# Attention on one core: softmax denominators from key tiles added in pairs by GpSimd, with six tiles of exponentials and a lag of four

## The chip, the cores and the metric

One core of a Trainium2 chip runs the whole program. The metric is the time of one execution in device microseconds; of several executions the median counts.

## The reference

The program computes a two-layer model on 2048 tokens (2 batches of 1024) with 512 channels: a recurrent time mix, a feed-forward part, an attention, a mixture of experts, each with a layer norm of the sum with its input. The change is in the attention:

```python
qkv = x @ qkv_w.T + qkv_b                      # 16 heads of 32 channels
q, k = _rope(q), _rope(k)
scores = jnp.einsum('bhqd,bhkd->bhqk', q, k) / np.sqrt(D)
# causal mask, softmax over the keys, product with v, output projection
```

For each head and query the result is a sum over the keys of exponential times v (the numerator), divided by the sum of the exponentials (the denominator).

## The kernel before

The work of the attention's inner part (`attend`) is cut into 8 units, each one batch and 4 heads (`HG`). Scores are kept turned: keys on the 128 partitions, 512 queries along the free axis. A unit has 12 steps (`STEPS`): 4 key tiles for the first 512 queries, 8 for the second. The last four steps of each half lie on the diagonal: they use only the queries from the tile on, so 512, 384, 256 and 128 of them. In each step

- TensorE makes the scores of the 4 heads (L1592) in three banks of PSUM (`st`), and between them `pieces` of the row maxima of a later unit (L1131), which VectorE reduces (L1143, L1146) from three other banks;
- ScalarE takes the exponential of each head (L1569) into one slot of `pt`, in SBUF; `pt` has 3 slots, one per step in flight;
- on the diagonal, GpSimd clears the part above it for all four heads (L1552);
- two steps later (`LAG = 2`) TensorE multiplies the slot with v into `num` and with a tile of ones into `den` (`pv`, L1610). Each of the two is eight instructions, which run beside each other in four column groups of 32 and accumulate in PSUM over the steps of a half.

After the last step of a half ScalarE copies `den` and `num` to SBUF (`copy_out`), VectorE inverts the denominator in 4 chunks and multiplies (`invert`, L1633, L1636), and SP stores the result. Each engine goes through its own list in order; the text calls the step whose scores are made the iteration, so that iteration 9 ends with the products of step 7.

SP's list per unit: wait until the unit before is done, then seven loads of 512 KB for the unit after the next (`mx.load`, L1101), then three stores and three loads of expert weights (`NarrowWeights`: L1837, L1825), which GpSimd casts to bf16 on the side (L1831, three per unit, at step 4), then the results and two rows of negated maxima (`load_rows`, L1111), which a transpose at step 9 (`TURN_STEP`, L1156) and ScalarE and VectorE make. Units 6 and 7 load no later unit. After `attend` comes `attend_out`, the output projection with its bias and layer norm.

Of the kernel before, what the change touches and what calls it, by code (L numbers as in the profile page):

```python
# [1418 lines left out]
class OutWeights:  # L1419


    def __init__(self, b):
        self.raw = b.sb("raw", [P, KT, C])
        self.w = b.pair("w", [P, KT, C])
        self.bias = b.sb("bias", [P, C])
        self.loaded, self.bias_loaded = b.sem("loaded"), b.sem("bias_loaded")
        self.hi_ready, self.lo_ready = b.sem("hi_ready"), b.sem("lo_ready")

    def load(self, sp, a):
        sp.dma_start(self.raw[:, :, :], a["outT"].rearrange("(k p) c -> p k c", p=P)).then_inc(self.loaded, DMA)  # L1430
        sp.dma_start(self.bias[:, :], a["out_bias"].partition_broadcast(P)).then_inc(self.bias_loaded, DMA)

    def high(self, act):
        act.wait_ge(self.loaded, DMA)
# [8 lines left out]
def attend(nc, a, o_out, mx, ow):  # L1443
# [7 lines left out]
    NS = len(STEPS)  # L1451
    DIAGS = sum(j >= qc * TT for qc, j in STEPS)
    LAST_PIECES, TURN_STEP, FRONT = 8, 9, 12
    LAG = 2
    PT = LAG + 1
    ST = 3
    DIVIDE_CHUNKS = 4
    CHUNK = TB // DIVIDE_CHUNKS
    DIVIDE_LAST, DIVIDE_FIRST = 2, 7
    assert NS % PT == 0 and NS * HG % ST == 0 and NP % 3 == 0 and QC == 2 and (UNITS - 2) % SLOTS == 0  # L1460
    with Bench(nc, "at_") as b:
        mx.add_slot(b)
# [10 lines left out]
        pv_done, copied = b.sem("pv_done"), b.sem("copied")  # L1473
# [29 lines left out]
        def place(g):  # L1503

            return g // NS, g % NS

        @block.sync
        def _(sp):
            def store(u, qc):
                sp.wait_ge(divided, u * QC + qc + 1)  # L1510
                sp.dma_start(o_out[u * P:(u + 1) * P, qc * TB:(qc + 1) * TB], num_sb[:, qc, :])\
                    .then_inc(o_stored[qc], DMA)

            ow.load(sp, a)
            for u in range(UNITS):
                if u + 2 < UNITS:
                    at_least(sp, pv_done, u * NS)
                    mx.load(sp, u + 2)
                for n in range(PER_UNIT):
# [9 lines left out]
            for n in range(PER_UNIT):  # L1529
                narrow.store(sp, (UNITS - 1) * PER_UNIT + n)  # L1530
            narrow.finish(sp)
            for qc in range(QC):
                sp.wait_ge(o_stored[qc], UNITS * DMA)

        @block.gpsimd
        def _(pool):
            pool.memset(ones[:, :], 1.0).then_inc(ones_small_set, 1)
            pool.wait_ge(ones_small_set, 1)
            mx.set_ones(pool, SLOTS - 1)

            for u in range(UNITS):
                for s in range(NS):
                    if s == TT:
                        for n in range(PER_UNIT):
                            narrow.narrow(pool, u * PER_UNIT + n)
                    if diag(s) is None:
                        continue
                    pool.wait_ge(exp_done, (u * NS + s + 1) * HG)
                    part = pt[:, s % PT, :, diag(s):diag(s) + P]
                    alone(pool)  # L1550

                    pool.affine_select(out=part, in_=part, compare_op=ALU.is_ge, fill=0.0, base=0,  # L1552
                                       pattern=[[0, HG], [1, P]], channel_multiplier=-1).then_inc(masked, 1)

        @block.scalar
        def _(act):
            def copy_out(u, qc):
                act.wait_ge(pv_done, u * NS + ENDS[qc] + 1)
                at_least(act, o_stored[qc], u * DMA)
                act.activation(den_sb[:, qc, :], den[:, :], ACT.Copy).then_inc(copied, 1)  # L1560
                act.activation(num_sb[:, qc, :], num[:, :], ACT.Copy).then_inc(copied, 1)  # L1561

            def exps(u, s):
                off = diag(s) or 0

                at_least(act, pv_done, u * NS + s - LAG)
                for h in range(HG):
                    act.wait_ge(scores_done, (u * NS + s) * HG + h + 1)
                    act.activation(pt[:, s % PT, h, off:TB], st[(s * HG + h) % ST][:, off:TB], ACT.Exp,  # L1569
                                   scale=SCALE).then_inc(exp_done, 1)  # L1570

            for g in range(UNITS * NS):
                u, s = place(g)
                exps(u, s)
                if g >= LAG and place(g - LAG)[1] in ENDS:
                    ended, at = place(g - LAG)
                    copy_out(ended, ENDS.index(at))
                if s == TURN_STEP and u + 1 < UNITS:
                    mx.negate_high(act, u + 1)
            copy_out(UNITS - 1, QC - 1)  # L1580
            ow.high(act)

        @block.tensor
        def _(pe):
# [13 lines left out]
            def pv(u, s):  # L1598
                qc, kt = STEPS[s]
                off = diag(s) or 0  # L1600
                pe.wait_ge(exp_done, (u * NS + s + 1) * HG)
                if diag(s) is not None:
                    pe.wait_ge(masked, u * DIAGS + diags(s) + 1)
                if kt == 0:
                    at_least(pe, copied, (u * QC + qc) * 2)
                first, last = kt == 0, s in ENDS
                for out, lhs in ((num, None), (den, ones)):
                    for h in range(HG):
                        rows = slice(h * HD, (h + 1) * HD)
                        mm = pe.matmul(out[rows, off:TB], vv[u % SLOTS][:, kt, rows] if lhs is None else lhs[:, :],  # L1610
                                       pt[:, s % PT, h, off:TB], start=first, stop=last, skip_group_check=True)
                mm.then_inc(pv_done, 1)

            pe.wait_ge(ones_small_set, 1)
# [10 lines left out]
            for g in range(UNITS * NS - LAG, UNITS * NS):  # L1625
                pv(*place(g))

        @block.vector
        def _(dve):
            def invert(u, qc, chunk):  # L1630
                cols = slice(chunk * CHUNK, (chunk + 1) * CHUNK)
                dve.wait_ge(copied, (u * QC + qc + 1) * 2)
                dve.reciprocal(den_sb[:, qc, cols], den_sb[:, qc, cols]).then_inc(inverted, 1)  # L1633
                if chunk == DIVIDE_CHUNKS - 1:
                    dve.wait_ge(inverted, (u * QC + qc + 1) * DIVIDE_CHUNKS)
                    dve.tensor_tensor(num_sb[:, qc, :], num_sb[:, qc, :], den_sb[:, qc, :], ALU.mult).then_inc(divided, 1)  # L1636

            for g in range(UNITS * NS):
                u, s = place(g)
# [16 lines left out]
def attend_out(nc, a, src, dst, o_in, ow):  # L1656

    with Bench(nc, "ao_") as b:
        w, bias = ow.w, ow.bias
# [9 lines left out]
        def _(sp):  # L1669
# [8 lines left out]
                             .rearrange("(k p) t -> p k t", p=P)).then_inc(o_loaded, DMA)  # L1678

            load_o(0)  # L1680
            ln.load(sp, 0)
            load_o(1)
            ln.load(sp, 1)
# [51 lines left out]
        def _(dve):  # L1735
# [6 lines left out]
            def add(i):  # L1742
                for t in range(TT):
                    if t == 0:
                        dve.wait_ge(ow.bias_loaded, DMA)
# [979 lines left out]
```

## Time and profile before

| | |
|---|---|
| median of 3 runs | 1767.76 us (1767.13 to 1769.95) |
| the profiled execution | 1771.97 us, span 1770.3 us |
| TensorE (PE) busy | 1505.0 us, 85% of the span |
| VectorE (DVE) busy | 1051.4 us, 59% |
| ScalarE (ACT) busy | 570.4 us, 32% |
| GpSimd (POOL) busy | 513.4 us, 29% |

The profile is one execution recorded by the hardware. Busy times are of the whole program; the attention's inner part runs from about 1033 to 1380 us of the span. PEld is TensorE's loading of weights, which overlaps its products; SPq is SP's queue of DMA issues. Times in the rows are microseconds from the start of the span. In a row of the list in order of time the first number is the start, the second the time to the end of the last of the instructions joined in it (xN), and the bracket holds the idle time before and what ended it.

### The profile page before, as it was taken

What the parts mean: (1) busy time and instruction counts of PE and PEld (TensorE: products, weight loads), DVE (VectorE), ACT (ScalarE), POOL (GpSimd) and SP (SyncE); (2) the same over time, 40 slices, a digit from 0 to 9 for tenths busy, and PEclk for the clock granted to TensorE, in tenths of its full rate; (3) what the DMA queues carried; (4) which work ended last, traced back from release to release, by engine and by line L of the source; (5) the groups of instructions that cost most, each with busy time, mean ns of one, the idle gap of its engine ahead of it and who ended that gap; (6) DMA issues with size and microseconds to landing.
All of it is one profiled execution on the core that took longest, in us unless ns stands there. A gap on an engine that the chain in (4) does not pass through costs nothing. (4 is left out here: it accounts for less than half of the span.)

```text
span 1770.3 us, 22657 instructions
## 1 busy us (share of the span) xinstructions
PE 1505.0 (85%) x7632; PEld 1086.3 (61%) x7632; DVE 1051.4 (59%) x1889; ACT 570.4 (32%) x1011; POOL 513.4 (29%) x399
## 2 busy tenths in 40 slices
PE   6889648889999999999599979999998557888774
PEld 5678526668788788888477744444443435665442
DVE  6898848874554554551332767777772673574435
ACT  4232132351341341340221145555555203322333
POOL 0332328851340340340232221222222011005550
PEclk9999869999999999999799989999999787999997
DMA  5101062120430430320557764666622447522225
GB/s 190 47 25 48 24 238 92 60 72 0 143 100 19 141 96 24 109 81 12 190 177 223 234 183 121 191 187 181 174 96 95 164 152 274 196 72 72 79 75 199
DMA packets 103914, 214.97 MB, mean 121 GB/s; under 512 B 9040, under 2 KB 35024, under 8 KB 103696
## 3 DMA queue, kind: packets, MB, share of 16 engines
q1 hardware_dynamic: 100080, 203.57, 35.5%
q0 software_dynamic: 3744, 10.23, 1.8%
q8 instruction: 53, 0.87, 0.2%
q14 instruction: 37, 0.30, 0.1%
HBM read 153.34 MB, written 60.16 MB: 121 GB/s over the span
## 5 line engine op out<-in xcount | busy, mean ns | idle before, releaser
L788 POOL TENSOR_TENSOR ff_w_lo<-ff_raw,ff_w_hi 128x1024 fp32r<-128x1024 f32 x64 | 165.9, 2593 | 180.0 <-ACT ff_w_hi L830 180.0
L1569 ACT ACTIVATE at_pt<-at_st 128x512 f32<-128x512 f32 (+3 forms) x384 | 164.3, 497 | 146.2 <-PE at_st L1592 145.2
L1009 DVE TENSOR_TENSOR ff_h_lo<-ff_hf,ff_h_hi 128x512 f32 (+1 forms) x64 | 142.0, 2218 | 62.8 <-ACT ff_h_hi L847 62.8
L97 PE MATMUL ff_gate<-ff_x_hi,ff_w_lo 128*128 128x512 f32 x256 | 104.3, 407 | 17.7 <-issue 11.9
L1592 PE MATMUL at_st<-mx_qp,mx_kp 98*128 98x512 f32 (+3 forms) x288 | 103.5, 391 | 17.3 <-ACT at_pt L1569 9.4
L98 PE MATMUL ff_gate<-ff_x_lo,ff_w_hi 128*128 128x512 f32 x256 | 103.2, 403 | 0.0
L99 PE MATMUL ff_gate<-ff_x_hi,ff_w_hi 128*128 128x512 f32 x256 | 103.0, 402 | 0.0
L97 PE MATMUL ff_dn<-ff_down_hi,ff_h_lo 128*128 128x512 f32 x256 | 100.3, 392 | 0.1
L1592 PEld LDWEIGHTS at_st<-mx_qp,mx_kp 98*128 98x128 f32 x288 | 53.9, 194 | 74.6 <-issue 42.7
L99 PE MATMUL ff_dn<-ff_down_hi,ff_h_hi 128*128 128x512 f32 x256 | 99.7, 389 | 0.0
L97 PE MATMUL ff_up<-ff_x_hi,ff_w_lo 128*128 128x512 f32 x256 | 99.6, 389 | 0.0
L99 PE MATMUL ff_up<-ff_x_hi,ff_w_hi 128*128 128x512 f32 x256 | 99.6, 389 | 0.0
L98 PE MATMUL ff_dn<-ff_down_lo,ff_h_hi 128*128 128x512 f32 x256 | 99.6, 389 | 0.0
L98 PE MATMUL ff_up<-ff_x_lo,ff_w_hi 128*128 128x512 f32 x256 | 99.6, 389 | 0.0
L830 ACT ACTIVATE ff_w_hi<-ff_raw 128x1024 fp32r<-128x1024 f32 x64 | 67.8, 1059 | 98.2 <-PE ff_up L99 83.9
L1143 DVE CUSTOM_DVE_ANT_0 mx_mx<-mx_mx,mx_mask 128x256 f32<-128x256 f32 (+3 forms) x172 | 83.0, 489 | 24.4 <-PE mx_mx L1131 23.2
L1005 DVE SCALAR_TENSOR_TENSOR ff_hf<-ff_up,ff_sc,ff_hf 128x512 f32<-128x512 f32 x64 | 47.9, 748 | 82.3 <-PE ff_up L99 75.8
L1552 POOL TENSOR_SCALAR_AFFINE_SELECT at_pt<-at_pt 128x512 f32<-128x512 f32 x64 | 40.4, 635 | 159.6 <-ACT at_pt L1569 159.6
L1146 DVE TENSOR_REDUCE mx_tops<-mx_mx 128x1 f32<-128x512 f32 x100 | 68.7, 687 | 24.5 <-PE mx_mx L1131 24.4
L1610 PE MATMUL at_den<-at_pt,at_ones 128*32 128x512 f32 (+3 forms) x768 | 81.7, 498 | 0.0
L1131 PE MATMUL mx_mx<-mx_kp,mx_qp 96*128 96x512 f32 (+1 forms) x208 | 75.0, 368 | 5.5 <-ACT mx_neg_hi L1161 2.4
L1633 DVE RECIPROCAL at_den_sb<-at_den_sb 128x128 f32<-128x128 f32 x64 | 59.1, 936 | 34.1 <-ACT at_num_sb L1561 34.1
(356 smaller groups left out, 3692.7 us busy)
## 6 DMA issues: line engine op xcount, KB each, us to landing
ff_raw<-in_Wug SPq DMA_DIRECT2D x64, 512.0 KB, 3.6
at_raw<-in_expert_gu SPq DMA_DIRECT2D x16, 704.0 KB, 11.6
mx_qp<-q_hi SPq DMA_DIRECT2D x12, 512.0 KB, 5.6
mx_kp<-k_hi SPq DMA_DIRECT2D x12, 512.0 KB, 10.5
at_raw<-in_expert_d SPq DMA_DIRECT2D x8, 768.0 KB, 13.6
expert_gu_bf<-at_cast SPq DMA_DIRECT2D x16, 352.0 KB, 11.5
ex_e_gu<-expert_gu_bf SPq DMA_DIRECT2D x8, 704.0 KB, 8.3
tm_raw_x<-in_xT SPq DMA_DIRECT2D x4, 1024.0 KB, 6.4
```

Of the source, the lines that this page charges most:

```text
L97: pe.matmul(out, cut_l(ll), cut_r(rh), start=first, stop=False, **kw)
L98: pe.matmul(out, cut_l(lh), cut_r(rl), start=False, stop=False, **kw)
L99: return pe.matmul(out, cut_l(lh), cut_r(rh), start=False, stop=last, **kw)
L788: pool.tensor_tensor(w[j][1][:, :, :, :], raw[:, j], f32(w[j][0][:, :, :, :]), ALU.subtract)\
L830: act.activation(w[j][0][:, :, :, :], raw[:, j], ACT.Copy).then_inc(w_hi_ready, 1)
L1009: dve.tensor_tensor(h_lo[:, bass.ds(n + j, 1), :], hf[:, j:j + 1, :], f32(h_hi[:, bass.ds(n + j, 1), :]), ALU.subtract).then_inc(h_lo_read ...
L1131: pe.matmul(bank[:, 0:hi - lo], self.qp[j][0:R_MAX, h, qt * P:(qt + 1) * P], self.kp[j][0:R_MAX, h, lo:hi], start=True, stop=True).then_in ...
L1143: dve.tensor_tensor_reduce(piece, piece, self.mask[:, TB - (hi - lo):], 1.0, -3e38, ALU.add, ALU.max, out)\
L1146: dve.reduce_max(out, piece, AX.X).then_inc(self.piece_read, 1)
L1569: act.activation(pt[:, s % PT, h, off:TB], st[(s * HG + h) % ST][:, off:TB], ACT.Exp, scale=SCALE).then_inc(exp_done, 1)
L1592: pe.matmul(st[(s * HG + h) % ST][:, off:TB], kp[j][0:ROWS, h, kt * P:(kt + 1) * P], qp[j][0:ROWS, h, qc * TB + off:(qc + 1) * TB], start= ...
L1610: mm = pe.matmul(out[rows, off:TB], vv[u % SLOTS][:, kt, rows] if lhs is None else lhs[:, :], pt[:, s % PT, h, off:TB], start=first, stop= ...
```

## The change

The exponentials of two neighbouring key tiles are added by GpSimd, in place, into the slot of the first; the product with ones runs once per such pair, two steps after the addition's place, four after the second tile's scores (`DEN_LAG = 4`). The numerator keeps one product per tile and its lag of two. `pt` has six slots. The denominator is copied out on its own (`den_out`), two iterations after the numerator, into one buffer in place of two, and VectorE's division moves two steps (first half of the queries: one). SBUF for the three slots comes from the expert weights' buffers (3 to 2 each) and from the bias of the output projection, which is loaded in `attend_out`. GpSimd casts two pieces of weights at step 5 and one at step 11; SP's stores and loads of them change places.

```diff
-    LAG = 2
-    PT = LAG + 1
+    LAG, DEN_LAG = 2, 4
+    PT = DEN_LAG + 2
-    DIVIDE_LAST, DIVIDE_FIRST = 2, 7
+    DIVIDE_LAST, DIVIDE_FIRST = 4, 8
-        num_sb, den_sb = b.sb("num_sb", [P, QC, TB]), b.sb("den_sb", [P, QC, TB])
+        num_sb, den_sb = b.sb("num_sb", [P, QC, TB]), b.sb("den_sb", [P, TB])
...
         @block.sync
...
                 if u + 2 < UNITS:
-                    at_least(sp, pv_done, u * NS)
+                    at_least(sp, num_done, u * NS)
                     mx.load(sp, u + 2)
-                for n in range(PER_UNIT):
-                    if u:
-                        narrow.store(sp, (u - 1) * PER_UNIT + n)
-                    narrow.load(sp, u * PER_UNIT + n)
+                n = u * PER_UNIT
+                if u:
+                    narrow.store(sp, n - 1)
+                narrow.load(sp, n)
+                narrow.load(sp, n + 1)
                 if u:
                     store(u - 1, 1)
+                narrow.store(sp, n)
+                narrow.store(sp, n + 1)
+                narrow.load(sp, n + 2)
...
         @block.gpsimd
...
+            def add_pair(u, s):
+                off = diag(s) or 0
+                pool.wait_ge(num_done, u * NS + s)
+                pool.wait_ge(exp_done, (u * NS + s + 1) * HG)
+                pool.wait_ge(masked, u * DIAGS + diags(s + 1))
+                into = pt[:, (s - 1) % PT, :, off:TB]
+                pool.tensor_tensor(into, into, pt[:, s % PT, :, off:TB], ALU.add).then_inc(summed, 1)
+
+            for g in range(UNITS * NS):
+                u, s = place(g)
+                mask(u, s)
+                if g >= LAG and (g - LAG) % 2:
+                    add_pair(*place(g - LAG))
+                if s == TT + 1:
+                    for n in range(PER_UNIT - 1):
+                        narrow.narrow(pool, u * PER_UNIT + n)
+                if s == NS - 1:
+                    narrow.narrow(pool, (u + 1) * PER_UNIT - 1)
+            add_pair(UNITS - 1, NS - 1)
...
         @block.scalar
...
+            def den_out(u, qc):
+                act.wait_ge(pv_done, (u * NS + ENDS[qc] + 1) // 2)
+                at_least(act, divided, u * QC + qc)
+                act.activation(den_sb[:, :], den[:, :], ACT.Copy).then_inc(den_copied, 1)
...
         @block.tensor
...
+            def denominator(u, s):
+                qc, kt = STEPS[s]
+                off = diag(s - 1) or 0
+                pe.wait_ge(summed, (u * NS + s + 1) // 2)
+                if kt == 1:
+                    at_least(pe, den_copied, u * QC + qc)
+                for h in range(HG):
+                    mm = pe.matmul(den[h * HD:(h + 1) * HD, off:TB], ones[:, :], pt[:, (s - 1) % PT, h, off:TB],
+                                   start=kt == 1, stop=s in ENDS, skip_group_check=True)
                 mm.then_inc(pv_done, 1)
...
                 if g >= LAG:
-                    pv(*place(g - LAG))
+                    numerator(*place(g - LAG))
+                if g >= DEN_LAG and (g - DEN_LAG) % 2:
+                    denominator(*place(g - DEN_LAG))
...
 class NarrowWeights:
-    BUFFERS = 3
+    BUFFERS = 2
```

## Rows read from the trace of the kernel before

**Rows 1.** Stretches: length, busy PE, PEld, DVE, ACT, POOL (instructions), clock, DMA, GB/s.

```profile
1120.00:1163.00 43.00, 40.58 (x293) 20.49 (x292) 33.85 (x96) 22.92 (x54) 9.18 (x12) 1.00 0.64 183
...
1206.00:1249.00 43.00, 41.03 (x287) 20.35 (x287) 32.47 (x91) 22.08 (x52) 9.16 (x11) 0.96 0.62 175
```

**Rows 2.** In order of time, TensorE, around the start of a unit.

```profile
1154.51 1.04 PE L1610 MATMUL at_den<-at_pt,at_ones 128*32 128x512 f32 x8
1155.49 0.28 PE L1156 MATMUL mx_mx<-mx_ident,mx_tops 128*32 128x128 f32 x1
...
1159.58 1.04 PE L1610 MATMUL at_den<-at_pt,at_ones 128*32 128x512 f32 x8
1160.56 0.33 PE L1592 MATMUL at_st<-at_qp,at_kp 98*128 98x128 f32 x1
...
1164.07 0.83 PE L1610 MATMUL at_den<-at_pt,at_ones 128*32 128x384 f32 x8
1164.83 0.50 PE L1592 MATMUL at_st<-mx_qp,mx_kp 98*128 98x512 f32 x1
...
1167.19 0.61 PE L1610 MATMUL at_den<-at_pt,at_ones 128*32 128x256 f32 x8
1167.73 0.44 PE L1592 MATMUL at_st<-mx_qp,mx_kp 98*128 98x384 f32 x1
...
1169.75 0.40 PE L1610 MATMUL at_den<-at_pt,at_ones 128*32 128x128 f32 x8
1170.08 0.38 PE L1592 MATMUL at_st<-mx_qp,mx_kp 98*128 98x256 f32 x1
...
1299.90 0.40 PE L1610 MATMUL at_den<-at_pt,at_ones 128*32 128x128 f32 x8
```

**Rows 3.** In order of time, SP's queue: the first of seven loads.

```profile
1085.58 0.33 SPq L1101 DMA_DIRECT2D mx_qp<-q_hi  x1
...
1170.21 0.33 SPq L1101 DMA_DIRECT2D at_qp<-q_hi  x1
...
1258.05 0.33 SPq L1101 DMA_DIRECT2D mx_qp<-q_hi  x1
```

**Rows 4.** In order of time, GpSimd: casts of units 1 and 5.

```profile
1107.67 1.36 POOL L1831 CAST at_cast<-at_raw 128x1408 bf16<-128x1408 f32 x1 [16.12 <-DMA at_raw<-in_expert_gu]
1110.25 1.36 POOL L1831 CAST at_cast<-at_raw 128x1408 bf16<-128x1408 f32 x1 [1.22 <-DMA at_raw<-in_expert_gu]
...
1280.16 1.36 POOL L1831 CAST at_cast<-at_raw 128x1408 bf16<-128x1408 f32 x1 [16.13 <-DMA at_raw<-in_expert_gu]
```

**Rows 5.** Waits from 1033 to 1374: us in total, times, longest.

```profile
POOL at_cast L1831 <- DMA at_raw<-in_expert_gu: 96.5, 12, 16.6
```

**Rows 6.** Groups by line: busy us, mean ns of one, idle before.

```profile
L788 POOL TENSOR_TENSOR ff_w_lo<-ff_raw,ff_w_hi 128x1024 fp32r<-128x1024 f32 x64 | 165.9, 2593 | 180.0 <-ACT ff_w_hi L830 180.0
...
L1266 POOL TENSOR_TENSOR qkv_part_lo<-qkv_whole,qkv_part_hi 128x512 fp32r<-128x512 f32 x32 | 41.2, 1288 | 112.0 <-ACT qkv_part_hi L1295 112.0
...
L1636 DVE TENSOR_TENSOR at_num_sb<-at_num_sb,at_den_sb 128x512 f32<-128x512 f32 x16 | 11.1, 692 | 0.5
```

**Rows 7.** In order of time, a GpSimd and a VectorE instruction that overlap.

```profile
499.16 2.40 POOL L788 TENSOR_TENSOR ff_w_lo<-ff_raw,ff_w_hi 128x1024 fp32r<-128x1024 f32 x1 [3.04 <-ACT ff_w_hi L830]
499.73 2.38 DVE L1009 TENSOR_TENSOR ff_h_lo<-ff_hf,ff_h_hi 128x512 f32 x1 [0.93 <-ACT ff_h_hi L847]
```

**Rows 8.** Stretches of TensorE: length, busy (instructions), granted clock, DMA share, GB/s.

```profile
1374.00:1376.00 2.00, 0.00 (x0) 0.78 0.00 0
```

**Rows 9.** In order of time, TensorE, start of the output projection.

```profile
1390.26 0.77 PE L97 MATMUL ao_bank<-ow_w_hi,ao_o_lo 128*128 128x512 f32 x1 [17.86 <-DVE ao_o_lo L1739]
...
1395.52 0.43 PE L97 MATMUL ao_bank<-ow_w_hi,ao_o_lo 128*128 128x512 f32 x1
```

**Rows 10.** In order of time, the end of the attention's inner part.

```profile
1370.12 0.64 POOL L1552 TENSOR_SCALAR_AFFINE_SELECT at_pt<-at_pt 128x512 f32<-128x512 f32 x1 [2.12 <-ACT at_pt L1569]
...
1372.48 0.60 ACT L1560 ACTIVATE at_den_sb<-at_den 128x512 f32<-128x512 f32 x1 [2.48 <-PE at_den L1610]
...
1378.11 0.92 SPq L1837 DMA_DIRECT2D expert_gu_bf<-at_cast  x2
```

More of the change, by code:

```diff
@@ L1424, in __init__ @@
         self.w = b.pair("w", [P, KT, C])
-        self.bias = b.sb("bias", [P, C])
-        self.loaded, self.bias_loaded = b.sem("loaded"), b.sem("bias_loaded")
+        self.loaded = b.sem("loaded")
         self.hi_ready, self.lo_ready = b.sem("hi_ready"), b.sem("lo_ready")
@@ L1505, in place, with pairs_before @@
             return g // NS, g % NS
+        def pairs_before(g):
+            return max(g, 0) // 2
         @block.sync
@@ L1528, in _ @@
             store(UNITS - 1, 1)
-            for n in range(PER_UNIT):
-                narrow.store(sp, (UNITS - 1) * PER_UNIT + n)
+            narrow.store(sp, UNITS * PER_UNIT - 1)
             narrow.finish(sp)
@@ L1539, in _, with mask @@
             mx.set_ones(pool, SLOTS - 1)
[L1541 to L1553, printed above, removed]
+            def mask(u, s):
+                if diag(s) is None:
+                    return
+                pool.wait_ge(exp_done, (u * NS + s + 1) * HG)
+                part = pt[:, s % PT, :, diag(s):diag(s) + P]
+                alone(pool)
+                pool.affine_select(out=part, in_=part, compare_op=ALU.is_ge, fill=0.0, base=0,
+                                   pattern=[[0, HG], [1, P]], channel_multiplier=-1).then_inc(masked, 1)
@@ L1574, in _ @@
                 exps(u, s)
-                if g >= LAG and place(g - LAG)[1] in ENDS:
-                    ended, at = place(g - LAG)
-                    copy_out(ended, ENDS.index(at))
+                for back, out in ((LAG, num_out), (DEN_LAG, den_out)):
+                    if g >= back and place(g - back)[1] in ENDS:
+                        ended, at = place(g - back)
+                        out(ended, ENDS.index(at))
                 if s == TURN_STEP and u + 1 < UNITS:
                     mx.negate_high(act, u + 1)
-            copy_out(UNITS - 1, QC - 1)
+            num_out(UNITS - 1, QC - 1)
+            den_out(UNITS - 1, QC - 1)
             ow.high(act)
@@ L1596, in scores, with numerator @@
                         mx.piece(pe, of, of % SLOTS, of // SLOTS, n)
-            def pv(u, s):
+            def numerator(u, s):
                 qc, kt = STEPS[s]
@@ L1604, in pv @@
                 if kt == 0:
[L1605 to L1611, printed above, removed]
+                    at_least(pe, num_copied, u * QC + qc)
+                for h in range(HG):
+                    rows = slice(h * HD, (h + 1) * HD)
+                    mm = pe.matmul(num[rows, off:TB], vv[u % SLOTS][:, kt, rows], pt[:, s % PT, h, off:TB],
+                                   start=kt == 0, stop=s in ENDS, skip_group_check=True)
+                mm.then_inc(num_done, 1)
+            def denominator(u, s):
[4 more added lines that the diff above has]
+                    at_least(pe, den_copied, u * QC + qc)
+                for h in range(HG):
+                    mm = pe.matmul(den[h * HD:(h + 1) * HD, off:TB], ones[:, :], pt[:, (s - 1) % PT, h, off:TB],
+                                   start=kt == 1, stop=s in ENDS, skip_group_check=True)
                 mm.then_inc(pv_done, 1)
@@ L1621, in _ @@
                 if g >= LAG:
-                    pv(*place(g - LAG))
+                    numerator(*place(g - LAG))
+                if g >= DEN_LAG and (g - DEN_LAG) % 2:
+                    denominator(*place(g - DEN_LAG))
                 if s == TURN_STEP and u + 1 < UNITS:
                     mx.turn(pe, u + 1)
-            for g in range(UNITS * NS - LAG, UNITS * NS):
-                pv(*place(g))
+            for g in range(UNITS * NS, UNITS * NS + DEN_LAG):
+                if g - LAG < UNITS * NS:
+                    numerator(*place(g - LAG))
+                if (g - DEN_LAG) % 2:
+                    denominator(*place(g - DEN_LAG))
         @block.vector
@@ L1631, in invert @@
                 cols = slice(chunk * CHUNK, (chunk + 1) * CHUNK)
[L1632 to L1633 removed]
+                dve.wait_ge(den_copied, u * QC + qc + 1)
+                if chunk == DIVIDE_CHUNKS - 1:
+                    dve.wait_ge(num_copied, u * QC + qc + 1)
+                dve.reciprocal(den_sb[:, cols], den_sb[:, cols]).then_inc(inverted, 1)
                 if chunk == DIVIDE_CHUNKS - 1:
                     dve.wait_ge(inverted, (u * QC + qc + 1) * DIVIDE_CHUNKS)
[L1636 removed]
+                    dve.tensor_tensor(num_sb[:, qc, :], num_sb[:, qc, :], den_sb[:, :], ALU.mult).then_inc(divided, 1)
             for g in range(UNITS * NS):
@@ L1658, in attend_out @@
     with Bench(nc, "ao_") as b:
-        w, bias = ow.w, ow.bias
+        w, bias = ow.w, b.sb("bias", [P, C])
+        bias_loaded = b.sem("bias_loaded")
         raw_o = b.sb("raw_o", [P, 2, KT, TB])
@@ L1680, in _ @@
             load_o(0)
+            sp.dma_start(bias[:, :], a["out_bias"].partition_broadcast(P)).then_inc(bias_loaded, DMA)
             ln.load(sp, 0)
```

18 lines of the change are left out of this document (10 added, 8 removed).

## The prediction, written before the result

> **What bounds the kernel now.** I read the page first, then the attention stage alone, because the change touches nothing else of weight. In the table of stretches a unit of this stage (one batch, four heads) takes some 43 us, TensorE is busy for 40.6 of them, VectorE for 33.9, GpSimd for 9.2, and the granted clock is full or, in one stretch of the two shown, 0.96 [rows 1]. So TensorE sets the pace and GpSimd looks free. The list of TensorE in order of time then shows one unit's end and the next one's start: each iteration is scores (with pieces of the row maxima between them), then a product for the numerator, then one for the denominator [rows 2]. Next I read SP's own list, for the moment at which each unit issues the loads of the unit after next (call it T): 1085.58, 1170.21 two units on, 1258.05 another two on; the fifth cycle ends 0.46 us after the denominator product of 1299.90, as the first began 0.46 us after its own [rows 2, 3]. That is 42.3 us a cycle for the first two and the fifth, 43.9 for the two between, 214.8 for five. Last come GpSimd's list and the waits: the casts of the expert weights start 22.1 us after T in the first of the five units, 22.1 in the last (21.6 to 22.6 over the five), and before them GpSimd waits for the load, 96.5 us in all [rows 3 to 5]. That wait costs nothing today: only four masks stand behind it, and none is wanted before iteration 10.
>
> **What the change removes.** A denominator product over 512 columns holds TensorE until the next group starts: 0.98 us (1159.58 to 1160.56); over 384 columns 0.76, 256 columns 0.54, 128 columns 0.33 [rows 2]. A unit has steps of 512 (six), 384, 256 and 128 (two each): 5.88 + 1.52 + 1.08 + 0.66 = 9.14 us. After it, six pairs take the width of their first step: four of 512 and two of 256, 3.92 + 1.08 = 5.00 us. So 4.1 us go per unit, 33 us in eight. This is certain work on the engine that sets the pace; it would be a gain of that size if everything that TensorE now waits for were early enough.
>
> **What it adds on GpSimd.** Six additions per unit over 4 x 384, 4 x 128, 4 x 512, 4 x 512, 4 x 384 and 4 x 128 elements of a partition. No row shows one; the nearest are the same operation over 512 elements (1.29 us) and 1024 (2.59 mean, 2.40 in most, as in the one shown) [rows 6, 7]. From 1.29 and 2.40 the step is 2.17 ns an element: 4.6 us for 2048, 3.5 for 1536, 1.3 for 512. Below, the one-input cast of 1408 elements in 1.36 us [rows 4] would make it 2.0; above, four of the 512 rows, 5.2. I take 4.6, as it is the same operation on the same engine. Per unit 18.8 us join the 9.2, and GpSimd has room for them in 43. The question is when.
>
> **Where the additions stand in GpSimd's queue.** The order per iteration is mask, addition of the pair that ended two iterations ago, and in iteration 5 two casts; the third cast is in iteration 11. The addition for steps 4 and 5 is in iteration 7, so it stands behind both casts. The casts wait for loads that SP issues behind the seven loads of T, as before. First load: T + 22.1. The second started its cast 2.58 us later in the rows [rows 4], with one store of 352 KB ahead of its 704 KB; that store now comes later, so I give it two thirds, 1.7: T + 23.8. Cast 1.36: T + 25.2. Addition 4.6: T + 29.8. When does TensorE want it? The denominator of iteration 9 started at 1154.51 in the unit whose T was 42.3 before 1170.21, that is 1127.9: T + 26.6. Ahead of it then ran denominators of steps 0 to 6 (5.55 us), now those of four pairs, the two last of the unit before among them (two of 512, two of 256: 3.04 us), and T itself is 0.33 earlier, as it no longer follows the denominator of step 11: T + 24.4. So TensorE stands for about 5.4 us in iteration 9, in each of the five units that load for a later one. Behind the waiting product stand scores of iteration 10, so ScalarE and VectorE run dry too.
>
> **The cycle that follows.** From that product on TensorE is in order again. In the rows from 1154.51 to 1169.75 it took 15.24 us to the point where numerator 11 was done; less denominators 8, 9 and 10 (0.98, 0.76, 0.54), plus the pair's that comes into iteration 11 (0.98): 13.9 us, and 0.1 more until SP issues (1170.08 to 1170.21) [rows 2, 3]. The next addition (iteration 9, behind two masks of 0.64 and 4.6 long) ends at T + 35.7 and is in time. New cycle: 29.8 + 13.9 + 0.1 = 43.8 us against 43.0 on average. The saving is used up by the wait, and a little more.
>
> **The clock on top.** At the stage's end TensorE fell idle at about 1372.4 (the copy that waited for it starts at 1372.48); in 1374 to 1376 the granted clock averaged 0.78, and after the idle time the first matmul, at 1390.26, took 0.77 us, one at 1395.52 took 0.43: 5.3 us at 1.2 GHz in place of 2.4 [rows 8 to 10]. A stall of 5.4 us should end at 1.2 GHz as well. What it costs: nothing at least, half of 5.3, 2.6, at most. The two cycles of 43.9 with a clock below 1 cost 1.6 over the others [rows 1, 3]. I take 2.0, between these, since part of iteration 10 waits for ScalarE and VectorE anyway. Cycle 45.8; five cycles 229.0 less 214.8: **+14.2 us**.
>
> **The other units.** Unit 0 has its weights early (no loads for a later unit stand behind). Up to T of unit 1 it loses denominators 0 to 11 (9.14) and runs four pairs (three of 512, one of 256: 3.48): **-5.7**. Unit 6: -4.1, but there the addition of iteration 7 meets the division of the unit before on VectorE; ScalarE's copy of the denominator now waits for that division, since there is one buffer for it, and the exponentials of step 8 stand behind the copy. I give it 2.0 of the addition's 4.6 (the bounds are 0 and 4.6): **-2.1**. Unit 7 up to its last mask: denominators 0 to 8 went (7.51) and five pairs came (three of 512, two of 256: 4.02): **-3.5**. Then the tail: after the last mask, which ended at 1370.76, the copy began 1.7 us later [rows 10]. Now an addition of 3.5, a cast of 1.5 (1536 columns, by the 1.36 for 1408), an addition of 1.3 and a product of 0.54 lie in between: 6.8, so 5.1 more; two stores of weights fewer at the end give back 0.9 [rows 10]: **+4.2**. Two edits I cost at nothing. SP now waits for each pair of casts in mid-unit, with the third weight load and the two rows of maxima behind it; but the casts end at T + 25.2, and the maxima are turned only at 1155.49, T + 27.6 [rows 2]. If the casts came later than that, the rows would be late by as much, with three iterations before they are wanted. The bias load moves into the next stage, behind its first load and ahead of the layer norm's; TensorE starts there at 1390.26 and the bias is added after its first tile [rows 9]. Without that cover it would cost its own transfer, 256 KB.
>
> Sum: 14.2 - 5.7 - 2.1 - 3.5 + 4.2 = +7.1 us on a profiled execution of 1771.97 us (span 1770.3). That execution lies 4.2 above the median of the three runs, 1767.76, to which I add the difference: **1775 us**.
>
> **Rivals.** (1) *The wait, but no loss of clock*: five cycles of 43.8, +4.2 in place of +14.2: -2.9, 1765. For it: in three of five cycles no clock was lost. Against it: none of them held a stall of 5 us. (2) *The additions are in time, the saving stays*: -5.7 - 5 x 4.1 - 4.1 - 3.5 + 4.2 = -29.6, 1738. It is decided by the second load: its cast would have to end by T + 24.4 - 4.6, so it must land by T + 18.4. Against it stand five of five units at 21.6 or later for the load ahead; for it only that GpSimd is free otherwise. Were the addition 2.0 instead of 4.6, the stall would be 2.8 and the cycle 41.2 before any clock, 1752. (3) *The division is held by the additions in every unit*: VectorE's two-input operation over 512 columns takes 0.69 alone [rows 6], but 2.38 where it started 0.57 us into one of GpSimd's, ending 0.55 after it [rows 7]. The division of a unit's first half now falls where the addition of iteration 11 (3.5 us) runs; VectorE's next maxima are late by up to that, three banks of PSUM hide about half: 1.7 to 3.4 a unit over five, +8.5 to +17, 1783 to 1792. The Trainium skill (SBUF — State Buffer, "Who interferes with whom") states it as a rule, that a VectorE instruction with two inputs in SBUF contends with a GpSimd one that reads SBUF. By that rule the division never overlaps an addition; the trace agrees in the pair of rows just named, 2.38 against 0.69.
>
> **Chances.** Forecast 0.54 (1768 to 1782 by the bounds of addition and clock), (1) 0.18, (2) 0.12, (3) 0.16. A measurement of this kernel tells 0.2%, 3.5 us, from no change. Slower: most of the forecast and all of (3), 0.62. Same: the forecast's low end and half of (1), 0.18. Faster: (2) and the rest of (1), 0.20. The range reaches from inside (1) with the shorter addition, 1756, to the upper end of (3), 1790, and leaves out (2) and little else.
>
> **What would show it.** In the changed profile: denominator products halved in number; casts still starting 22 us after T, each addition of 2048 elements near 4.6 us and the first of them right behind the second cast; TensorE waiting some 5 us per unit for it, in iteration 9, with a granted clock of a half behind it; units 0, 6 and 7 shorter. If the additions run ahead of the casts' loads, or the loads land before T + 18, the prediction is wrong towards (2); if additions take 2 us, half way there.

## The result and the profile after

The changed kernel takes 1792.2 us (median of 6 runs, 1787.3 to 1797.9) against 1768.2 us of the kernel before beside it: ratio 1.0135, 95% interval 1.0116 to 1.0155. It is slower by 24 us, where +7 was expected; the time lies 2 us above the range. The profiled execution took 1794.9 us, its span 1793.2.

First the stretches from one T to the next (T as in the prediction, the first of a unit's seven loads), units 2 and 3 (columns as in [rows 1]):

```profile
1135.17:1183.99 48.82, 42.24 (x245) 21.46 (x241) 34.97 (x93) 22.96 (x53) 27.90 (x17) 0.83 0.56 156
1183.99:1231.66 47.67, 39.58 (x245) 19.74 (x241) 34.53 (x93) 22.89 (x53) 27.88 (x17) 0.89 0.60 160
```

TensorE makes fewer products (245 instructions, before 293 in 43 us), and the four units still take 48.2 us on average in place of 43.1, at granted clocks of 0.83 to 0.89 in place of 0.96 to 1.00. SP's first of seven loads, in order of time (to be set beside [rows 3]; the other two came at 1135.17 and 1231.66):

```profile
1086.58 0.32 SPq L1101 DMA_DIRECT2D mx_qp<-q_hi  x1
...
1183.99 0.33 SPq L1101 DMA_DIRECT2D at_qp<-q_hi  x1
...
1279.20 0.32 SPq L1101 DMA_DIRECT2D mx_qp<-q_hi  x1
```

The four cycles take 48.6, 48.8, 47.7 and 47.5 us. GpSimd in order of time, unit 2, whose T is 1135.17 (to be set beside [rows 4]):

```profile
1157.11 1.36 POOL L1880 CAST at_cast<-at_raw 128x1408 bf16<-128x1408 f32 x1 [11.50 <-DMA at_raw<-in_expert_gu]
1158.83 1.36 POOL L1880 CAST at_cast<-at_raw 128x1408 bf16<-128x1408 f32 x1 [0.37 <-ACT at_pt L1597]
1160.16 4.49 POOL L1563 TENSOR_TENSOR at_pt<-at_pt 128x2048 f32<-128x2048 f32 x1
...
1175.80 3.44 POOL L1563 TENSOR_TENSOR at_pt<-at_pt 128x1536 f32<-128x1536 f32 x1
```

The casts start at T + 21.9 and + 23.7, and the addition of steps 4 and 5 (addition 5 below) ends at T + 29.5. TensorE, same unit: the sum that waits for it, and what came after (four rows of many):

```profile
1164.70 1.94 PE L1650 MATMUL at_den<-at_pt,at_ones 128*32 128x512 f32 x8 [5.18 <-POOL at_pt L1563]
...
1170.30 1.94 PE L1638 MATMUL at_num<-at_pt,at_vv 128*32 128x512 f32 x8
...
1176.92 1.93 PE L1650 MATMUL at_den<-at_pt,at_ones 128*32 128x512 f32 x8
...
1183.75 1.04 PE L1650 MATMUL at_den<-at_pt,at_ones 128*32 128x512 f32 x8
```

It waited 5.18 us (4.8 to 5.5 in the five units), and groups that take 1.04 at the full clock take 1.94 until 1178.8. The granted clock was half from 1163.0 to 1180.0, for 17 us; in units 1, 3, 4 and 5 it was half for 13, 10, 10 and 10 us. VectorE beside the addition of 1175.80, and its products of the division that start between 1080 and 1330 (the second view: instructions of one line with shortest, median and longest ns, first and last start):

```profile
1177.52 2.27 DVE L1683 TENSOR_TENSOR at_num_sb<-at_num_sb,at_den_sb 128x512 f32<-128x512 f32 x1
```

```profile
L1683 DVE TENSOR_TENSOR at_num_sb<-at_num_sb,at_den_sb x11: 691/2096/2293, 1080.7 to 1321.0; 128x512 f32<-128x512 f32 x11
```

The product started 1.72 us into the addition and ended 0.55 us behind it. Before, it took 0.69 each time [rows 6]. Of these 11, the six for the first half of a unit's queries take 2.10 to 2.29; the five for the second half still take 0.69, because addition 5 comes too late to meet them. In units 3, 4 and 5 TensorE then stands 1.1 us for the maximum behind the held product, in unit 1 0.4, and in unit 2, where the clock is half until after the product, not at all. Unit 3:

```profile
1228.40 0.49 PE L1131 MATMUL mx_mx<-at_kp,at_qp 96*128 96x512 f32 x1 [1.12 <-DVE mx_tops L1143]
```

Last, the waits for an addition from 1085 to 1330, of TensorE's loading of weights and of its products:

```profile
PEld at_den L1650 <- POOL at_pt L1563: 30.3, 5, 6.4
PE at_den L1650 <- POOL at_pt L1563: 25.8, 5, 5.5
```

### The profile page after: what moved, and what is told of

Read it like the earlier page. It is cut to its first block and busy times, and to the rows that moved or that the text cites. A ratio compares the mean times of both kernels' runs of the same rounds, so it can differ in the third digit from the quotient of the medians.

```text
span 1793.2 us, 22118 instructions
## 1 busy us (share of the span) xinstructions
PE 1497.8 (84%) x7248; PEld 1083.0 (60%) x7248; DVE 1066.0 (59%) x1889; ACT 572.3 (32%) x1011; POOL 664.4 (37%) x447
## 5 line engine op out<-in xcount | busy, mean ns | idle before, releaser
L1563 POOL TENSOR_TENSOR at_pt<-at_pt 128x1536 f32<-128x1536 f32 (+2 forms) x48 | 148.4, 3098 | 2.9 <-PE at_num L1638 2.8
L97 PE MATMUL ff_gate<-ff_x_hi,ff_w_lo 128*128 128x512 f32 x256 | 104.4, 408 | 17.4 <-issue 12.0
L1131 PE MATMUL mx_mx<-mx_kp,mx_qp 96*128 96x512 f32 (+1 forms) x208 | 80.1, 392 | 5.4 <-DVE mx_tops L1143 2.6
L1266 POOL TENSOR_TENSOR qkv_part_lo<-qkv_whole,qkv_part_hi 128x512 fp32r<-128x512 f32 x32 | 41.2, 1287 | 114.8 <-ACT qkv_part_hi L1295 114.8
```

The lines of the kernel that those rows point to most:

```text
L97: pe.matmul(out, cut_l(ll), cut_r(rh), start=first, stop=False, **kw)
L1131: pe.matmul(bank[:, 0:hi - lo], self.qp[j][0:R_MAX, h, qt * P:(qt + 1) * P], self.kp[j][0:R_MAX, h, lo:hi], start=True, stop=True).then_in ...
L1563: pool.tensor_tensor(into, into, pt[:, s % PT, :, off:TB], ALU.add).then_inc(summed, 1)
```

## The experiments

Each is an edit of the changed kernel, or of an earlier experiment where that is said; "u" is a unit and "s" an iteration. Ratios are to the kernel before, run beside it.

**e1, the casts later.** `if s == TT + 1` becomes `if s == TT + 5`, so that additions 5 and 7 stand ahead of the casts.

> The two casts of a unit move from iteration 5 to iteration 9, behind the addition for steps 6 and 7; nothing else changes. Theory A (the addition for steps 4 and 5 stands behind casts that wait for a load 24 us into the unit; TensorE idles some 5 us and then runs at half clock for 12 to 15 us): the wait in iteration 9 goes and the low clock with it, the five cycles of 47.5 to 48.8 us fall to 40 to 42, the time to 1750 to 1762. Rival B (GpSimd's additions are too slow wherever the casts stand): TensorE still waits for additions, 1785 to 1795. Rival C (VectorE's division, held by the additions, sets the longer cycle): the cycle falls by 2 us or less, 1780 or more.

1815.1 us, 1.0253 (1.0235 to 1.0272): the expectation missed. SP waits in its order for the late casts and asks for the next unit's rows behind them; the waits show a new one at each unit's start:

```profile
PE at_st L1622 <- DMA mx_qp<-mx_neg_lo: 19.0, 5, 7.9
```

The old wait is all but gone (TensorE's weight loads wait 1.5 us in place of 30.3 for an addition), but as the edit made another transfer late, the time does not tell what that wait was worth.

**e2, the weights asked for first.** SP issues the weights' transfers ahead of the seven loads.

```diff
-                if u + 2 < UNITS:
-                    at_least(sp, num_done, u * NS)
-                    mx.load(sp, u + 2)
...
                 narrow.load(sp, n)
                 narrow.load(sp, n + 1)
+                if u + 2 < UNITS:
+                    at_least(sp, num_done, u * NS)
+                    mx.load(sp, u + 2)
```

> SP issues the store and the two loads of expert weights ahead of the seven loads for the unit after next; GpSimd's order stays as in the changed kernel, casts in iteration 5. Theory A: the loads land within 10 us of the unit's start, the casts run at once in iteration 5 and the addition behind them starts when numerator 4 is done; time 1745 to 1760, as with the casts moved. Rival B: 1785 to 1795. Rival C: 1780 or more. If the seven loads, now some 4 us later, are late for the row maxima of iterations 10 and 11, TensorE waits there for DMA instead.

1767.2 us, 0.9986 (0.9970 to 1.0003): 26 us less than the changed kernel. Addition 5 of unit 2 runs from 1140.06 to 1144.65 and its sum at 1150.44 waits for nothing. So the late casts were the stall. But at the full clock 3.0 of the 4.1 us a unit are still missing: units 1 and 2 take 41.2 us, before 42.3 (units 3 and 4: 44.3 and 43.7 at clocks of 0.88 and 0.92). TensorE's two longest idle times in unit 2, and the two products of VectorE beside them:

```profile
1146.43 0.50 PE L1622 MATMUL at_st<-at_qp,at_kp 98*128 98x512 f32 x1 [1.70 <-ACT at_pt L1597]
...
1163.07 0.49 PE L1131 MATMUL mx_mx<-mx_kp,mx_qp 96*128 96x512 f32 x1 [1.12 <-DVE mx_tops L1143]
```

```profile
1143.38 1.82 DVE L1683 TENSOR_TENSOR at_num_sb<-at_num_sb,at_den_sb 128x512 f32<-128x512 f32 x1
...
1160.64 2.11 DVE L1683 TENSOR_TENSOR at_num_sb<-at_num_sb,at_den_sb 128x512 f32<-128x512 f32 x1
```

Both products now lie under an addition, two holds a unit where the changed kernel has one. Behind the first stands ScalarE's copy of the denominator, with the exponentials behind it; behind the second a maximum.

**e3, TensorE kept busy.** 20 matmuls, their results unused, fill the wait of iteration 9 in units 1 to 5.

```diff
+                if s == TURN_STEP and 0 < u < UNITS - 2:
+                    pe.wait_ge(mx.piece_read, (u + 2) * NP)
+                    for _ in range(20):
+                        pe.matmul(mx.bank[1][:, :], ...)
```

> The changed kernel with 20 more score-shaped matmuls (98 rows, 512 columns, result not used) in iteration 9 of units 1 to 5, ahead of the denominator product that waits: work is added, and it fills the wait. By theory A's second half (the low clock after the wait costs 4 to 5 us a unit, the wait itself is paid anyway) the granted clock stays full and the time falls by 18 to 25 us to 1767 to 1775, although 100 matmuls more are run. If the low clock cost only the 2 us a unit of the prediction: 1780 to 1784. If the clock is not what lengthens the cycle (rival C): 1790 to 1797.

1788.5 us, 1.0092 (1.0066 to 1.0118). The 1767 to 1775 of the first theory missed; the time lies between those of its two rivals. Unit 2 now lost almost no clock (0.97 from T to T) and took 46.3 us; from the end of addition 5 (1162.98) to the next T (1179.14) it was 16.2 us, not 13.9. In it:

```profile
1163.22 1.06 PE L1650 MATMUL at_den<-at_pt,at_ones 128*32 128x512 f32 x8
...
1175.88 0.50 PE L1131 MATMUL mx_mx<-mx_kp,mx_qp 96*128 96x512 f32 x1 [1.11 <-DVE mx_tops L1143]
```

```profile
1173.45 2.11 DVE L1688 TENSOR_TENSOR at_num_sb<-at_num_sb,at_den_sb 128x512 f32<-128x512 f32 x1
```

**e4, no additions.** The `add_pair` calls and the waits for `summed` are gone: the denominator sums every other tile only.

> The additions are left out, so the denominator sums only every other key tile; the casts stay in iteration 5 and the product with ones still runs once per pair. Theory A: casts that come late hold nothing that TensorE wants before iteration 10, so the whole saving shows: 1735 to 1748. Rival: if the casts or the new waits on ScalarE and SP alone hold the unit, 1760 or more.

1741.8 us, 0.9833 (0.9793 to 0.9872), as expected: without additions the saving stays, so the other edits of the change (two weight buffers, one buffer for the denominator, the bias load) cost little.

**e5, e6, e7, no product under an addition.** In e2, in the changed kernel and in e3, the product becomes an operation of equal length (0.75 us) with one input. The multiplication by the inverse is left out.

```diff
-   dve.tensor_tensor(num_sb[:, qc, :], num_sb[:, qc, :], den_sb[:, :], ALU.mult).then_inc(divided, 1)
+   dve.reciprocal(num_sb[:, qc, 0:96], num_sb[:, qc, 0:96]).then_inc(divided, 1)
```

> The kernel of e2 (weights asked for first, additions not late), with VectorE's last step of the division, a product that reads two tensors in SBUF (0.69 us alone, 1.8 to 2.1 us under an addition of GpSimd's), replaced by a reciprocal of 96 columns, one SBUF input and about 0.7 us; this leaves the multiplication by the inverse out. Theory D (the product is held until GpSimd's addition ends, and ScalarE's copy of the denominator and TensorE's maxima wait behind it): of e2's 41.2 a unit 1.5 to 2.5 go, in six units, so 1750 to 1759 us, and no instruction of VectorE's over 1.1 us. Theory C (what is left of the additions' cost in e2 is the clock alone): 1764 to 1769 us.

> The changed kernel with the same replacement. Here the additions are late as well. Theory D: of the 18 to 19 us from the end of the late addition to the next unit, 1.4 to 2 go (the product of 2.1 us becomes 0.7), so 1778 to 1785 us, cycles of 46 to 47. Theory C: the hold lies beside the low clock's longer matmuls and costs nothing by itself: 1789 to 1793 us.

> The changed kernel with the 20 filler matmuls in the wait, as in e3, and the product replaced as well. If the low clock and the held product together are what the chain behind the late addition took beyond the 13.9 us of the kernel before, the chain is back at 14 to 15 us, the units that keep their clock take 43.8 to 45.0 us, and the time is 1773 to 1781 us (e3's 1788.5 less 1.4 to 2 in six units, since e3 kept its clock in some units only). If something else lies in the chain, 1785 to 1789 us.

e5: 1745.1 us, 0.9844 (0.9825 to 0.9862), 25 us less than e2 by the ratios and a little better than forecast. All 16 of the replaced operations take 0.752 to 0.755 us, under an addition or not. Unit 2's idle time in iteration 8 falls from 1.70 to 0.62 and the one of 1.12 is gone:

```profile
1143.33 0.50 PE L1622 MATMUL at_st<-at_qp,at_kp 98*128 98x512 f32 x1 [0.62 <-ACT at_pt L1597]
```

e6: 1789.7 us, 1.0096 (1.0077 to 1.0115). By the ratios that is 7 us less than the changed kernel, by the medians less those of the kernel before beside them 5 (19.0 against 24.0); the time itself missed theory D's range and lies at the lower end of theory C's; the two intervals just part (1.0115 and 1.0116). e7: 1779.4 us, 1.0038 (1.0027 to 1.0049), inside it. The stretch from the end of addition 5 to the next T, mean of units 1 to 4: changed kernel 18.6, e3 16.6, e6 17.4, e7 15.0 us. These means mix clocks: the filler kept the full clock behind the addition in units 2 and 4 alone. Six of the stretches, with the granted clock third from the end of each row (changed kernel units 2 and 3, e6 units 2 and 3, e3 and e7 unit 2):

```profile
1164.65:1183.99 19.34, 18.79 (x89) 9.80 (x93) 14.83 (x38) 6.67 (x17) 12.87 (x8) 0.60 0.04 15
1213.60:1231.66 18.06, 16.07 (x89) 8.07 (x93) 14.39 (x38) 6.60 (x17) 12.86 (x9) 0.79 0.05 18
1163.10:1179.55 16.45, 15.60 (x89) 8.07 (x93) 13.03 (x38) 6.61 (x17) 12.39 (x9) 0.79 0.05 18
1209.22:1228.56 19.34, 18.78 (x89) 9.81 (x93) 13.37 (x38) 6.67 (x17) 12.40 (x9) 0.60 0.05 17
1162.98:1179.14 16.16, 13.80 (x91) 6.89 (x93) 14.04 (x38) 6.53 (x17) 12.83 (x9) 1.00 0.05 18
1160.15:1174.75 14.60, 13.30 (x89) 6.89 (x93) 12.67 (x38) 6.54 (x17) 12.38 (x8) 1.00 0.06 20
```

At the full clock the held product is worth 1.5 us and at 0.79 1.6; at 0.60 both kernels take 19.34.

**e8, the reciprocals elsewhere** (e2 with `DIVIDE_LAST, DIVIDE_FIRST = (4, 4, 5, 5), (8, 8, 9, 10)`).

> The kernel of e2, nothing left out, with the division's four reciprocals put at other steps (4, 4, 5, 5 for the second half in place of 4 to 7, and 8, 8, 9, 10 for the first half in place of 8 to 11), so that both products should fall between two of GpSimd's additions. Theory D: the products take 0.7 us and the time is that of e5 within 4 us, 1748 to 1760, faster than the kernel before. Theory C: 1764 to 1770. If the earlier reciprocals hold the maxima up instead, 1768 to 1775.

1763.1 us, 0.9948 (0.9933 to 0.9963): the median product is back at 0.692 us, yet only 7 of e5's 25 us came: TensorE's waits for maxima grew (14.7 us from 1085 to 1300, in e2 8.2, in e5 2.2). That is the mechanism of the third case, though the time lies below its range.

**e9, the product on GpSimd** (e2 with the product ahead of addition 5 and behind the cast of iteration 11), **e10 and e11, the start.** 30 unused matmuls in TensorE's wait ahead of unit 0, in the changed kernel (e10) and in e9 (e11).

```diff
+            def product(u, qc):
+                pool.wait_ge(num_copied, u * QC + qc + 1)
+                pool.wait_ge(inverted, (u * QC + qc + 1) * DIVIDE_CHUNKS)
+                pool.tensor_tensor(num_sb[:, qc, :], num_sb[:, qc, :], den_sb[:, :], ALU.mult).then_inc(divided, 1)
...
+                if u and s == TT + LAG + 1:
+                    product(u - 1, 1)
```

> The kernel of e2, nothing left out, with the division's product moved from VectorE to GpSimd itself: ahead of addition 5 for the second half and behind the cast of iteration 11 for the first. It can no longer meet an addition, and VectorE's reciprocals stay where they were (e8 moved them and TensorE waited for the maxima). GpSimd gets 16 products of 512 columns, 1.3 us each by its addition of the same size; addition 5 then ends at about 1149 in place of 1144.7, its product runs at 1150.4, so nothing should wait. Theory D (the hold of VectorE's product by an addition is what e2 had left): near e5, 1745 to 1754 us, faster than the kernel before by about 1%. If moving the product only moves the wait (addition 5 late, or ScalarE's copy of the denominator behind it): 1760 to 1770.

> The changed kernel with 30 filler matmuls (results not used) in TensorE's 8.1 us wait ahead of unit 0, 0.24 us each at the full clock, so some 7.3 us of it. In the changed kernel unit 0 ran at the half clock from 1035 to 1046.5 and kept only about 1 us of the 5.7 that its removed products should have given. If that clock is why: the first of seven loads of unit 1 comes 3.5 to 5.5 us earlier after the stage's start, and the time is 1786 to 1789 us. If the gain of unit 0 goes to something else (ScalarE's exponentials, the maxima): no change, 1791 to 1793.

> The kernel of e9 with the filler matmuls of e10 ahead of unit 0. If both theories hold, 3.5 to 5.5 us below e9: 1740 to 1750 us. If the clock at the start costs nothing, as e9.

e9: 1764.9 us, 0.9965 (0.9945 to 0.9985), and e11 1766.6, 0.9966 (0.9948 to 0.9984). Both missed the theory's range and did as its alternative said. The copy now waits for GpSimd's product instead, 2.32 us in unit 2:

```profile
1145.49 0.60 ACT L1596 ACTIVATE at_den_sb<-at_den 128x512 f32<-128x512 f32 x1 [2.32 <-POOL at_num_sb L1559]
```

e10: 1792.3 us, 1.0133 (1.0111 to 1.0155), no change. Stretches of TensorE in unit 0 (columns as in [rows 8]), changed kernel and e10:

```profile
1035.00:1041.00 6.00, 5.83 (x17) 0.50 1.02 233
1041.00:1047.00 6.00, 6.00 (x21) 0.50 1.04 215
```

```profile
1041.00:1047.00 6.00, 5.62 (x27) 1.00 1.03 205
```

With the clock full, unit 0 (first scores to T of unit 1) took 47.1 us in place of 51.4; in the changed kernels without this filler it took 49.8 to 57.8, e4 without additions among them, at granted clocks of 0.71 to 0.85. But the filler ended 2 us late, and the four cycles behind it took 2.2 us more (units 3 and 4 49.6 and 49.3 us, at 0.83 in place of 0.89). The clock explains unit 0; the time did not get better by it.

**e12 and e13** meant to put the copy behind the product, in e2 and e9, but left the order as it was (ahead of the exponentials of iteration 8 is behind those of iteration 7).

> The kernel of e2, nothing left out, with one instruction of ScalarE moved: the copy of the first half's denominator, which waits for the second half's product, stands ahead of the exponentials of iteration 8 in place of behind those of iteration 7, where it fills an idle time of 0.8 us and the product is done. The products stay on VectorE and are still held (1.8 to 2.1 us). If the hold costs mainly by way of this copy (theory D1: the exponentials behind it come 1 to 2 us late, TensorE idles and its clock falls), most of the 22 us between e2 and e5 go: 1745 to 1757 us. If it costs mainly by way of the maxima that VectorE finds late (theory D2), 1760 to 1768.

> The kernel of e9 (products on GpSimd, where no addition can hold them) with the same copy moved. In e9 the copy waited 13.9 us in six times for GpSimd's product, TensorE idled 1.3 us behind the exponentials and the clock fell in every unit. D1: with both gone it is near e5, 1743 to 1752 us. D2: VectorE has no held product here, so as D1; a time of 1758 to 1766 as e9's would say that neither place is the cause and that the additions cost in another way.

They repeat e2 (1.0001, 0.9986 to 1.0017) and e9 (0.9981, 0.9962 to 1.0000), and say how far two measurements of one order differ: 0.15 and 0.16%.

**e14 and e15** move it: `den_out(u, 0)` behind the exponentials of iteration 8, in e2 and in e9. **e16** is e15 with `product(u - 1, 1)` behind `add_pair` in place of ahead of it.

> e12 and e13 put the copy into the same place of ScalarE's order as before (ahead of the exponentials of iteration 8 is behind those of iteration 7), so they repeat e2 and e9. Here the copy of the first half's denominator stands behind the exponentials of iteration 8; the rest is e2, products on VectorE and held. In e2 and e12 TensorE idles 1.70 us in iteration 8 where e5 idles 0.62, and 1.12 us in iteration 11 for a maximum behind the other held product where e5 idles nothing: 1.1 and 1.1 of the 2.4 us by which their units differ. So this takes 1.1 to 1.7 of each unit: units at the full clock of 39.5 to 40.2 us in place of 41.2, the idle of iteration 8 gone, 1755 to 1763 us, or 0.5 to 0.9% below e2. If the idle time stays, the copy was not what held the exponentials: 1766 to 1772.

> The same move in the kernel of e9 (products on GpSimd): neither the exponentials nor the maxima wait for a held product. By the two waits of 1.1 us each, units at the full clock of 38.0 to 39.0 us as in e5 and 1743 to 1753 us. If GpSimd's own 1.3 us products make its additions or masks late instead, 1755 to 1766 us and a wait of TensorE for GpSimd.

> The kernel of e15 with GpSimd's product of the second half behind addition 5 in place of ahead of it. In e15 addition 5 waited 5.3 us behind the product for VectorE's reciprocals, ended at 1148.96, and TensorE's sums waited for it (0.67 us, and the clock fell to the half for some 6 us after it). Here the addition runs from about 1139.5 to 1144 and the product behind it, done at 1145.3, when ScalarE's copy is reached. If that short wait and the clock after it are what keeps e15's units at 40.9 us against e5's 38.7: units of 38.5 to 39.5 us, 1746 to 1756 us. If the clock falls anyway: 1758 to 1765.

e14: 1766.5 us, 0.9969 (0.9959 to 0.9980), above the 1755 to 1763 expected. The idle time behind the copy is gone, and a maximum behind the same held product takes most of its place:

```profile
1145.38 0.50 PE L1131 MATMUL at_mx<-mx_kp,mx_qp 96*128 96x512 f32 x1 [0.89 <-DVE mx_tops L1146]
```

e15: 1761.8 us, 0.9928 (0.9902 to 0.9953). Neither waits now, but, as the second case had it, the sum of iteration 9 waits 0.67 us for the addition that stands behind the product; the clock of the unit is 0.92:

```profile
1125.78:1166.58 40.80, 39.03 (x242) 19.73 (x242) 34.74 (x90) 22.84 (x53) 29.76 (x20) 0.92 0.70 187
```

e16: 1748.1 us (1743.3 to 1749.8), 0.9879 (0.9859 to 0.9900): 1.2% faster than the kernel before and 2.5% faster than the changed one by the ratios, with the whole computation (its interval just parts from e15's). GpSimd and the stretch of unit 2:

```profile
1135.79 4.61 POOL L1568 TENSOR_TENSOR at_pt<-at_pt 128x2048 f32<-128x2048 f32 x1 [1.89 <-PE at_num L1650]
1140.34 1.31 POOL L1559 TENSOR_TENSOR at_num_sb<-at_num_sb,at_den_sb 128x512 f32<-128x512 f32 x1
```

```profile
1122.89:1160.74 37.85, 36.25 (x242) 18.66 (x241) 31.84 (x92) 22.93 (x54) 29.95 (x20) 1.00 0.74 201
```

The four cycles take 39.0, 37.85, 37.9 and 39.1 us, the last at a clock of 0.91. 37.85 us at the full clock is 4.4 below the 42.3 of before: the 4.1 us that the removed products are worth, and a little.

## Why the prediction missed, step by step

**Right.** The saving on TensorE (units of 37.9 in e16 and 38.7 in e4 at the full clock, before 42.3). The prices of the additions: 4.6, 3.5 and 1.3 us predicted, 4.53, 3.47 and 1.29 measured. Their place: the end of addition 5 at T + 29.8 predicted, 29.1 to 29.8 measured; TensorE's wait 5.4 predicted, 4.8 to 5.5 measured. That the wait costs more than the saving: e2 takes it away, with the low clock behind it, and gains 26 us. From the last T shown above to the next stage's first load, the fifth cycle, units 6 and 7 and the tail together, +2.1 was predicted (3.5 - 2.1 - 3.5 + 4.2) and +1.4 measured (127.0 us against 125.6 from the last of [rows 3]). That sum is nearer than its terms, by luck: the fifth cycle gave +5.2 in place of +3.5, unit 6 -2.2 for -2.1, unit 7 -4.9 for -3.5, the tail +3.1 for +4.2.

**Failed: "The cycle that follows", and the clock on top of it.** 13.9 us from addition 5 to the next T, plus 2.0 for the clock, was built from TensorE's own list, less and more products; measured are 18.6. The stretches shown with e7 split the 2.7 that it lacked. What was not in the sum is VectorE's product, held under the addition: 1.5 us a unit at the full clock (16.1 in e3, 14.6 in e7, units 2 and 4) and 1.6 at 0.79, but nothing at 0.60, where TensorE's slow matmuls cover the hold. The clock cost 2.0, as predicted, where it was half for 10 us (18.1 less 16.1, units 3 and 4), and 4.7 where it was half for 17 (19.3 less 14.6, unit 2): the bound of 2.6 rested on 5.3 us of half clock. Some 0.7 stay over in e7 at the full clock (14.6 against 13.9). A part of them is that a numerator's eight instructions hold TensorE for 0.99 us when scores follow (1164.42 to 1165.41 in e7) and for 0.88 when a denominator follows (1158.70 to 1159.58 before); no run settles the rest. So four cycles gave +20.2 us where 10.7 were predicted.

The prediction knew the held product and priced it in unit 6, but in units 1 to 5 it left it out of the sum and kept it as a rival to the wait, at 0.16, with 1.7 to 3.4 us a unit. It was no alternative: both happen in the same unit, one behind the other. By the rule of the Trainium skill (SBUF — State Buffer, "Who interferes with whom"), that a VectorE instruction with two inputs in SBUF contends with a GpSimd one that reads there, every product under an addition is held; the trace agrees, 2.27 us under one, 0.69 alone, and 0.75 for e5's one-input operation in all 16 places. In the changed kernel, with one held product a unit, the hold is worth 5 to 7 us (e6); with the wait gone and two held products, 25 (e5 against e2).

**Failed: unit 0.** -5.7 was predicted up to T of unit 1, and that T came 1.0 us later. The stage's first scores began 2.1 us later (1035.17, before 1033.08), which e7, with the same start, does not show (1033.23); the rest, 51.4 us in place of 52.5, is the clock: half until about 1046, before to about 1041, and low again from 1073 to 1081. e10 shows the unit at 47.1 us with the clock full, 5.4 below the 52.5 of before, which itself lost some clock. The step took the clock of the kernel before for granted when it removed work.

**The rivals.** (1) came nearest in e7, where both causes are taken out: +7 us by the ratio, against -2.9, the difference being mostly unit 0 (51.0 us) and the 1.1 by which e7's mean of 15.0 lies above 13.9 in each cycle. (2), additions in time, is e2, and did not give 1738 but 1767: with the additions in time the hold used up nearly all of the saving (e5 against e2). (3) came nearest to the time, 1783 to 1792, and in part by luck: its sum is the forecast's 1775 with a hold of 8.5 to 17 us added, of which e6 shows 5 to 7; most of the rest of the miss is unit 0 (6.7 us). The range was to end with (3), which by that sum is 1792 and not 1790.

**What carries the cost of a held product** was settled in steps: taking away one of its waiters moves the idle time to the other (e9, e14); taking away both brought a short wait of the sums for a late addition (e15); only with all three gone is the time back near e5's (e16). Of the 2.9 us between the units shown of e15 and e16 the wait is 0.67, and the rest goes with the clock. A dip to 0.92 also stands in e4's and e5's units 3 and 4 (40.8 to 40.9 us), where no sum waits for an addition, so what starts it is not shown.

## What to carry to other kernels

Before work is given to a free engine, look at what stands ahead of it in that engine's order, and at what each other engine runs beside it: the added instruction was late behind a cast that had been late for free, and it held a two-input operation of VectorE's by 1.1 to 1.6 us in most meetings, which TensorE paid wherever its own list did not cover it. Effects that can follow each other in one cycle are terms of one sum, not rivals. When a wait is removed and the time does not follow, read the next idle time of the bounding engine in one cycle, as often as it takes: here the two edits behind e2 that were tried alone gained 0.2% each, hardly more than two measurements of one order differ, and all three together 1.1%.

## What the runs showed of the hardware

The half clock lasted longer than the wait behind which it came, and not equally long: after 5.2 us of waiting in unit 2 about 15 us more at half (to 1180.0), with TensorE busy without a gap from 1168 on, and some 7 us more in units 3 and 4 after waits of 5.25 and 5.05; the prediction had 5.3. A GpSimd operation that started under one of VectorE's was long too: GpSimd's product of two tensors of 512 columns took 1.27 to 1.31 us in 15 of e16's 16 places, as its addition (1.29), but 3.11 in the last, which started at 1349.47, 0.22 us into a VectorE operation with two inputs (2.23 us), and ended 1.10 us behind it.
